# Eight-core attention block: columns of maxima by DMA for three groups, a later last projection, a second landing place for weights, other shares of the low parts, an interleaved end

## The chip, the cores and the metric

The kernel runs on all 8 cores of one Trainium2 chip. Each core takes one image of the batch of 8 and works alone: there is no traffic between cores. A core has TensorE (PE, matrix products into PSUM), VectorE (DVE), ScalarE (ACT), GpSimd (POOL) and SyncE (SP), which here only issues DMAs. The time is the device time of the slowest core in microseconds (us).

## What is computed

For each image x (768 channels, 32 x 32 = 1024 positions):

```python
xn = group_norm(x, 32 groups)                  # eps 1e-5
q, k, v = Wq @ xn, Wk @ xn, Wv @ xn            # 12 heads of 64 channels
attn = softmax(q^T k / 8, over the keys)       # 1024 x 1024 for each head
out = x + Wp @ (v @ attn^T)
```

Everything is float32. A product is made of three passes over numbers split in a high part (rounded for TensorE) and a low part (what rounding left): high x high, high x low, low x high. So nearly every operand needs a copy by ACT (its high part) and a subtraction by DVE or POOL (its low part).

## The kernel before

**Groups and steps.** Two heads share the 128 partitions, so there are 6 pairs of heads; each pair has two halves of 512 queries. That makes 12 groups g (0 to 11). A group has 8 steps, one for each 128 keys: 96 steps s in all, t = s % 8 is the place in the group. The order of the work is written out by hand: each engine walks over the same 96 steps and tables say what it does besides in which step; semaphores couple the engines.

**A step on TensorE.** `scores(s)` makes scores transposed (keys x queries, 4 products, line 461); `project_chunk` makes 4 or 5 of the 18 products of a projection n of q or k (24 projections, 4 chunks each, line 405), some 23 chunks ahead of the step; `maximum_unit` makes 2 products of high parts (line 439) from which DVE finds the row maxima of the next group; `weigh(s - 2)` weighs the values with the probabilities (2 products with the high parts, 2 with the low parts, line 478). In steps 79 to 95 the table `EARLY_AT` adds pieces of the output projection, 3 products each (`out_products`, line 490).

**A step on the others.** ACT computes exp twice from the same scores (`p` and, rounded, `p_hi`, lines 648 and 650), in two steps of each eight a projection's high parts, and now and then a piece of weights (`weights_hi`). POOL makes `p_lo = p - p_hi` (line 717), except in steps 86 to 95 (`LATE_LO`), where DVE makes it (line 853). DVE reduces the maxima (`half_max`, line 819), sums the probabilities (`parts`, line 847), and makes a projection's low parts 3 steps after its last chunk (line 812). Only three `p` and three `p_hi` exist, so exp of step s + 3 waits for all that reads those of step s.

**The maxima.** A group's negated maxima are used as one more contraction row of the scores, so scores(8g) waits with its second product for them (`top_in`). At t = 5 DVE joins the halves (`join_halves`, line 825), which gives 8 columns of 128 partitions; four 32 x 32 transposes (line 832) and a reduction to `turned` (line 839) make rows of them, and SP sends the rows with two DMAs (`send_maxima`, line 322).

**A group's end.** `take_low` (ACT) and `whole_heads` (DVE, line 858) take the values out of PSUM, the first product of the next group's `weigh` waits for that. DVE transposes and inverts the sums (`quads`, `compact`), SP stores them to DRAM (line 327) and reads them back spread over the partitions (line 334), POOL multiplies (`scale_heads`, line 727), ACT and POOL split the result (`split_hi`, line 665, and `split_lo`, line 731); the output projection reads the parts.

**Weights.** 18 pieces of 128 x 768 (12 of q and k, 6 of the output projection) come through one landing place, `raw_weights`, after the first four: SP waits for the low part of the piece before and then loads (`load_piece`, line 301). SP's queue is in order, so what is behind such a wait waits too.

**The end.** After step 95 TensorE makes what is left of 12 output tiles n (0 to 5 of the first half of the queries, 6 to 11 of the second); a tile is 18 products in 6 pieces kt of 3. Piece kt = 5 of tile 6 needs the last group's result. DVE adds x, SP stores.

## Time and profile before

| | |
|---|---|
| three runs | 467.64, 472.34, 471.77 us (median 471.77) |
| the profiled execution | 468.08 us |
| its span on the slowest core (core 5) | 466.5 us |
| spans of the eight cores | 462.1 to 466.5 us |
| busy: PE, DVE, POOL, ACT | 435.3, 362.8, 301.6, 287.4 us |

The span runs from the first to the last instruction of a core; the device time is 1.6 us longer. All rows below are of this one execution, and of core 5 where no other core is named. In rows of the timeline the first number is the start, the second how long the instruction (or the run of xN merged ones) lasted; what stands in brackets is the idle time of the engine before it and who ended it.

### The profile page before, as it was taken

What the parts mean: (1) busy time and instruction counts of PE and PEld (TensorE: products, weight loads), DVE (VectorE), ACT (ScalarE), POOL (GpSimd) and SP (SyncE); (2) the same over time, 40 slices, a digit from 0 to 9 for tenths busy, and PEclk for the clock granted to TensorE, in tenths of its full rate; (3) what the DMA queues carried; (4) which work ended last, traced back from release to release, by engine and by line L of the source; (5) the groups of instructions that cost most, each with busy time, mean ns of one, the idle gap of its engine ahead of it and who ended that gap; (6) DMA issues with size and microseconds to landing.
All of it is one profiled execution on the core that took longest, in us unless ns stands there. A gap on an engine that the chain in (4) does not pass through costs nothing.

```text
span 466.5 us, 7639 instructions; the slowest of 8 cores (462.1 to 466.5 us)
## 1 busy us (share of the span) xinstructions
PE 435.3 (93%) x1916; PEld 353.3 (76%) x1916; DVE 362.8 (78%) x501; ACT 287.4 (62%) x525; POOL 301.6 (65%) x147
## 2 busy tenths in 40 slices
PE   0899999999999999999999999999997998898897
PEld 0679999977777878777787877778774766576785
DVE  3667234069999999999999999999999988996311
ACT  1664311247777778768877777777788688855000
POOL 0646300037978879887897979987899899614400
PEclk9999999999999999999999999999999899999999
DMA  8573000012121211111121111112030111103561
GB/s 227 164 223 91 2 0 1 0 24 56 24 58 24 80 24 40 41 48 57 24 80 25 41 41 48 56 24 81 22 77 6 57 36 37 57 25 92 190 214 67
DMA packets 14488, 28.96 MB, mean 62 GB/s; under 512 B 2704, under 2 KB 2928, under 8 KB 14448
## 3 DMA queue, kind: packets, MB, share of 16 engines
q1 hardware_dynamic: 14448, 28.48, 21.8%
q8 instruction: 18, 0.29, 0.2%
q14 instruction: 22, 0.18, 0.1%
HBM read 18.94 MB, written 3.19 MB: 47 GB/s over the span
## 4 chain that ended last, share of the span: by engine, by line
PE 75%; DVE 9%; issue 6%; DMA 4%; ACT 3%; POOL 1%; SPq 1%; POOLq 0%; DVEq 0%; ACTq 0%
PE psum L405 18%; PE psum L478 16%; PE psum L461 15%; PE psum L422 11%; PE psum L439 9%; PE psum L490 7%; DVE parts L847 2%; DVE half_max L819 2%; DMA v<-in_x 2%; DMA recip_rows<-compact 1%; ACT p L648 1%; DVE p_lo L853 1%; ACT p_hi L650 1%; DVE stats L785 1%; DMA recip_all<-recip_rows 1%
## 5 line engine op out<-in xcount | busy, mean ns | idle before, releaser
L717 POOL TENSOR_TENSOR p_lo<-p,p_hi 128x1024 fp32r<-128x1024 f32 x86 | 205.9, 2404 | 45.3 <-ACT p_hi L650 45.2
L648 ACT ACTIVATE p<-psum 128x512 f32<-128x512 f32 x192 | 115.9, 604 | 73.0 <-PE psum L461 72.0
L819 DVE TENSOR_REDUCE half_max<-psum 128x2 f32<-128x1024 f32 x96 | 116.2, 1210 | 44.7 <-PE psum L439 42.9
L847 DVE TRANSPOSE_TENSOR_REDUCE parts<-p 128x32 f32<-128x1024 f32 x96 | 118.7, 1237 | 4.3 <-ACT p L648 2.1
L650 ACT ACTIVATE p_hi<-psum 128x512 fp32r<-128x512 f32 x192 | 116.6, 607 | 0.0
L405 PE MATMUL psum<-xn,w_parts 128*128 128x512 f32 x432 | 111.5, 390 | 0.8 <-DVE xn L805 0.8
L461 PE MATMUL psum<-q,k 128*128 128x512 f32 x384 | 107.2, 395 | 0.8 <-ACT p_hi L650 0.3
L405 PEld LDWEIGHTS psum<-xn,w_parts 128*128 128x128 f32 x432 | 81.0, 188 | 18.2 <-issue 1.2
L461 PEld LDWEIGHTS psum<-q,k 128*128 128x128 f32 x384 | 71.2, 189 | 21.2 <-issue 7.1
L478 PE MATMUL psum<-p_hi,v_parts 128*128 128x512 f32 x192 | 64.7, 398 | 2.0 <-DVE v L858 2.0
L439 PE MATMUL psum<-k,q 128*128 128x512 f32 (+1 forms) x192 | 59.6, 401 | 7.3 <-DVE half_max L819 6.0
L478 PE MATMUL psum<-p_lo,v_parts 128*128 128x512 f32 x192 | 63.9, 394 | 2.2 <-DVE p_lo L853 2.2
L439 PEld LDWEIGHTS psum<-k,q 128*128 128x128 f32 (+1 forms) x192 | 34.0, 188 | 19.7 <-issue 13.7
L478 PEld LDWEIGHTS psum<-p_hi,v_parts 128*128 128x128 f32 x192 | 35.8, 188 | 12.3 <-issue 5.3
L478 PEld LDWEIGHTS psum<-p_lo,v_parts 128*128 128x128 f32 x192 | 36.3, 189 | 11.1 <-issue 3.4
L721 POOL TENSOR_TENSOR v_parts<-v,v_parts 128x1024 fp32r<-128x1024 f32 x6 | 14.4, 2405 | 38.8 <-ACT v_parts L635 38.8
L712 POOL TENSOR_TENSOR w_parts<-raw_weights,w_parts 128x768 fp32r<-128x768 f32 x12 | 22.1, 1842 | 19.3 <-ACT w_parts L604 19.3
L686 ACT COPY v<-psum 128x384 f32<-128x384 f32 x16 | 7.7, 480 | 41.3 <-PE psum L422 41.2
L946 DVE TENSOR_TENSOR p<-psum,p 128x512 f32<-128x512 f32 x12 | 8.2, 692 | 26.7 <-PE psum L490 26.7
L422 PE MATMUL psum<-k,xn 128*128 128x384 f32 x128 | 27.1, 336 | 0.0
L731 POOL TENSOR_TENSOR xn<-v,xn 128x512 fp32r<-128x512 f32 x12 | 16.3, 1375 | 13.2 <-ACT xn L665 13.2
L422 PE MATMUL psum<-v_parts,xn 128*128 128x384 f32 x96 | 23.9, 334 | 0.0
(80 smaller groups left out, 450.2 us busy)
## 6 DMA issues: line engine op xcount, KB each, us to landing
raw_weights<-in_wqk SPq DMA_DIRECT2D x10, 384.0 KB, 3.4
v<-in_x SPq DMA_DIRECT2D x6, 512.0 KB, 9.3
k<-k SPq DMA_DIRECT2D x24, 128.0 KB, 2.3
q<-q SPq DMA_DIRECT2D x24, 128.0 KB, 2.3
recip_all<-recip_rows SPq DMA_DIRECT2D x24, 128.0 KB, 2.8
p<-in_x SPq DMA_DIRECT2D x12, 256.0 KB, 4.2
out<-p SPq DMA_DIRECT2D x12, 256.0 KB, 3.3
v<-in_wv SPq DMA_DIRECT2D x6, 384.0 KB, 3.4
```

Of the source, the lines that this page charges most:

```text
L405: mm = pe.matmul(psum[:, proj_bank(n), :], w_parts[w][:, wpart, kt * P:(kt + 1) * P], xn[:, xpart, kt, half * BANK:(half + 1) * BANK], sta ...
L422: mm = pe.matmul(psum[:, v_bank(j), 0:VC], xn[:, xpart, kt, tokens], wv_at(wpart, kt)[:, cols], start=(kt == 0 and (xpart, wpart) == PRODU ...
L439: mm = pe.matmul(banks[:, i, :], q[g % Q_SLOTS][rows_of, i, 0, t * P:(t + 1) * P], k[p % 2][rows_of, i, 0, h * BANK:(h + 1) * BANK], start ...
L461: mm = pe.matmul(psum[:, SCORES + i, :], k[p % 2][:, i, c, keys], q[g % Q_SLOTS][:, i, c, :], start=(c == 0), stop=(c == 1))
L478: mm = pe.matmul(psum[:, VALUES + i, :], v_parts[g // 2 % 2][:, t, 2 * i:2 * i + 2, :].rearrange("p f d -> p (f d)"), (p_hi, p_lo)[c][:, s ...
L490: mm = pe.matmul(psum[:, out_bank(n), :], wp_places[kt][wpart][:, ot * P:(ot + 1) * P], o_parts[:, opart, kt, half * BANK:(half + 1) * BAN ...
L648: act.activation(p32[:, s % P_SLOTS, place], psum[:, SCORES + i, :], ACT.Exp, scale=SCALE).then_inc(exp_done, 1)
L650: act.activation(p_hi[:, s % SPLITS, place], psum[:, SCORES + i, :], ACT.Exp, scale=SCALE).then_inc(p_hi_done, 1)
L712: pool.tensor_tensor(piece_to(r, 1), raw[raw_slot(r)], f32(piece_to(r, 0)), ALU.subtract).then_inc(w_lo_done, 1)
L717: pool.tensor_tensor(p_lo[:, s % SPLITS, :], p32[:, s % P_SLOTS, :], f32(p_hi[:, s % SPLITS, :]), ALU.subtract).then_inc(p_lo_done, 1)
L819: dve.tensor_reduce(half_max[:, :, u // 2, u % 2], banks, AX.X, ALU.max, negate=True).then_inc(max_done, 1)
L847: dve.tensor_reduce(parts[:, t, :], p32[:, s % P_SLOTS, :].rearrange("p (c j) -> p c j", j=SQUARE), AX.X, ALU.add, apply_transpose=True).t ...
```

## The change

1. For groups 9, 10 and 11 (`BY_DMA = 9`) the four transposes and the reduction to `turned` are left out. DVE joins the halves into `neg_columns`, and SP sends its 8 columns with 8 DMAs of 128 elements of 4 bytes, each from 128 partitions into one (`send_columns`).
2. The last projection (n = 23, the queries of group 11) is made in steps 73 to 76 and not in 69 to 72 (`DEFER = 4`), and its low part in step 77. Steps 69 to 72 have no chunk. The first maxima product of group 11 takes high parts alone.
3. Weight pieces 15 and 17 land in the last slot of `v32`, which is free by then. Pieces from 15 on are loaded 3 steps ahead, and 16 and 17 wait for one piece less. Piece 13 is used in step 77 and not in 75.
4. In each step SP now sends maxima before it stores and spreads the reciprocals, and loads weights last.
5. DVE makes `p_lo` in steps 84, 86, 88, 90 and 95; POOL makes it in all others. The last group's sums (of group 10) are turned, inverted and used one step later.
6. Early output pieces (2, 0) and (3, 0) change places with (0, 2) and (1, 2). At the end pieces 0 to 4 of tiles 6 and 7 come first, then the two pieces 5.

```diff
+    DEFER = 4
+    PROJ_STEPS = 4 * NPROJ - CHUNKS_BEFORE + DEFER
-    QUADS_AT, RECIP_AT, SCALE_AT = ([early] * (G - 1) + [late] for early, late in ((4, 1), (5, 2), (7, 5)))
+    QUADS_AT, RECIP_AT, SCALE_AT = ([early] * (G - 1) + [late] for early, late in ((4, 2), (5, 3), (7, 6)))
+    LAST_LO_AT = 77
+    BY_DMA = 9
+    TOP_DMAS = [2] * BY_DMA + [2 * QT] * (G - BY_DMA)
-    PIECE_AT |= {68: 12, 75: 13, 81: 14, 84: 15, 87: 16, 90: 17}
-    LOAD_BEFORE = 2
-    LATE_LO = tuple(range(86, 96))
+    PIECE_AT |= {68: 12, 77: 13, 81: 14, 84: 15, 87: 16, 90: 17}
+    LOAD_BEFORE = {r: 3 if r > 14 else 2 for r in range(PIECES)}
+    LOAD_AT = {s - LOAD_BEFORE[r]: r for s, r in PIECE_AT.items()}
+    SECOND = (15, 17)
+    LATE_LO = (84, 86, 88, 90, 95)
-    EARLY_AT = {79: ((0, 0),), 80: ((1, 0),), 81: ((0, 1),), 82: ((1, 1),), 85: ((0, 2),), 86: ((1, 2),), 87: ((2, 0),), 88: ((3, 0),),
+    EARLY_AT = {79: ((0, 0),), 80: ((1, 0),), 81: ((0, 1),), 82: ((1, 1),), 85: ((2, 0),), 86: ((3, 0),), 87: ((0, 2),), 88: ((1, 2),),
...
+        def chunk_at(s):
+            if 0 <= s < PROJ_STEPS - 2 * DEFER:
+                return s + CHUNKS_BEFORE
+            return s + CHUNKS_BEFORE - DEFER if PROJ_STEPS - DEFER <= s < PROJ_STEPS else None
...
             def load_piece(r):
-                wait(sp, w_lo_done, r - 1 if r <= FIRST_PIECES else r)
+                wait(sp, w_lo_done, r - 1 if r <= FIRST_PIECES or r > SECOND[0] else r)
+                if r == SECOND[0]:
+                    sp.wait_ge(v_lo_done, NP)
...
+            def send_columns(g):
+                sp.wait_ge(joined, g + 1)
+                for i in range(2):
+                    row = OTHER[i].start
+                    for t in range(QT):
+                        sp.dma_start(f32(q[g % Q_SLOTS][row:row + 1, i, 1, t * P:(t + 1) * P]).rearrange("a (n e) -> a n e", e=1),
+                                     f32(neg_columns[g % 2][:, i * QT + t:i * QT + t + 1])).then_inc(top_in, 16)
...
             for s in range(STEPS):
                 g, t = s // MT, s % MT
-                if s + LOAD_BEFORE in PIECE_AT:
-                    load_piece(PIECE_AT[s + LOAD_BEFORE])
                 if completed(s - 1) is not None:
                     copy_hi(completed(s - 1))
+                if g + 1 < G and t == JOIN_AT:
+                    send_maxima(g + 1) if g + 1 < BY_DMA else send_columns(g + 1)
                 if g > 0 and t == RECIP_AT[g]:
                     store_recip(g - 1)
                 if g > 0 and t == RECIP_AT[g] + 1:
                     spread_recip(g - 1)
-                if g + 1 < G and t == JOIN_AT:
-                    send_maxima(g + 1)
+                if s in LOAD_AT:
+                    load_piece(LOAD_AT[s])
...
-            for n in range(len(OUTS)):
+            for n in range(KT):
+                out_products(n, KT - 1)
+
+            for n in (KT, KT + 1):
                 wait(pe, y_done, n - len(OUT_BANKS) + 1)
-                for kt in range(KT - 1 if n < KT else 0, KT):
+                for kt in range(KT - 1):
+                    out_products(n, kt)
+            for n in (KT, KT + 1):
+                out_products(n, KT - 1)
...
             def join_halves(g):
                 dve.wait_ge(max_done, (g + 1) * UNITS)
-                wait(dve, flips, TURNS * g)
-                dve.tensor_reduce(neg_max[:, 0:2 * QT].rearrange("p (i t) -> p i t", i=2), half_max[:], AX.X, ALU.min).then_inc(joined, 1)
+                if g < BY_DMA:
+                    wait(dve, flips, TURNS * g)
+                    place = neg_max[:, 0:2 * QT]
+                else:
+                    place = neg_columns[g % 2][:]
+                dve.tensor_reduce(place.rearrange("p (i t) -> p i t", i=2), half_max[:], AX.X, ALU.min).then_inc(joined, 1)
```

How it moves instructions is seen at three places. The first is TensorE in steps 70 to 72; before, a row of projection products (from `xn` and `w_parts`) stands behind each row of scores (from `q` and `k`):

```order
538 L461 MATMUL psum<-q,k 128x512 x4
539 L405 MATMUL psum<-xn,w_parts 128x512 x5
540 L439 MATMUL psum<-k,q 128x512 x2
541 L478 MATMUL psum<-p_hi,v_parts 128x512 x2
542 L478 MATMUL psum<-p_lo,v_parts 128x512 x2
543 L461 MATMUL psum<-q,k 128x512 x4
544 L405 MATMUL psum<-xn,w_parts 128x512 x4
```

and now:

```order
537 L487 MATMUL psum<-q,k 128x512 x4
538 L465 MATMUL psum<-k,q 128x512 x2
539 L504 MATMUL psum<-p_hi,v_parts 128x512 x2
540 L504 MATMUL psum<-p_lo,v_parts 128x512 x2
541 L487 MATMUL psum<-q,k 128x512 x4
```

The 18 products have moved four steps down. The second place is DVE in steps 84 to 86; before:

```order
322 L847 TENSOR_REDUCE parts<-p 128x32
323 L874 TENSOR_REDUCE compact<-quads 32x32
324 L825 TENSOR_REDUCE neg_max<-half_max 128x8
325 L878 RECIPROCAL compact<-compact 32x32
326 L832 STREAM_TRANSPOSE flipped<-neg_max 32x32 x4
327 L847 TENSOR_REDUCE parts<-p 128x32
328 L839 TENSOR_REDUCE turned<-flipped 8x128
329 L847 TENSOR_REDUCE parts<-p 128x32
330 L853 TENSOR_TENSOR p_lo<-p,p_hi 128x1024
```

and now:

```order
318 L886 TENSOR_REDUCE parts<-p 128x32
319 L913 TENSOR_REDUCE compact<-quads 32x32
320 L892 TENSOR_TENSOR p_lo<-p,p_hi 128x1024
321 L864 TENSOR_REDUCE neg_columns<-half_max 128x8
322 L917 RECIPROCAL compact<-compact 32x32
323 L886 TENSOR_REDUCE parts<-p 128x32 x2
324 L892 TENSOR_TENSOR p_lo<-p,p_hi 128x1024
```

The transposes are gone, and the low part of step 84 stands ahead of the join of group 11's maxima. The third place is SP in steps 79 to 89; before, three loads of weights, each with its wait, stand ahead of the store of reciprocals and of the maxima:

```order
70 L301 DMA raw_weights<-in_wp 128x768 x3
71 L327 DMA recip_rows<-compact 32x32
72 L322 DMA q<-turned 1x4x128 x2
73 L334 DMA recip_all<-recip_rows 64x512 x2
74 L301 DMA raw_weights<-in_wp 128x768
```

and now:

```order
70 L319 DMA raw_weights<-in_wp 128x768
71 L319 DMA v<-in_wp 128x768
72 L319 DMA raw_weights<-in_wp 128x768
73 L339 DMA q<-neg_columns 1x128x1 x8
74 L353 DMA recip_rows<-compact 32x32
75 L360 DMA recip_all<-recip_rows 64x512 x2
76 L319 DMA v<-in_wp 128x768
```

The columns come first, and the store of the reciprocals is behind eight issues.

## Rows read from the trace of the kernel before

**Rows 1.** The page's list of busy time: share of the span, instructions
```profile
PE 435.3 (93%) x1916; PEld 353.3 (76%) x1916; DVE 362.8 (78%) x501; ACT 287.4 (62%) x525; POOL 301.6 (65%) x147
```
**Rows 2.** Busy time by windows: PE, PEld, DVE, ACT, POOL, clock, DMA
```profile
310.10:337.26 27.16, 26.88 (x117) 21.46 (x116) 25.87 (x36) 20.62 (x39) 22.89 (x11) 1.00 0.17 45
...
347.04:364.75 17.71, 13.82 (x51) 9.39 (x50) 17.24 (x23) 13.35 (x26) 16.83 (x9) 0.95 0.08 21
...
398.18:419.50 21.32, 18.63 (x80) 14.32 (x79) 20.75 (x23) 15.03 (x29) 7.79 (x5) 1.00 0.11 34
```
**Rows 3.** Timeline of DVE, steps 69 and 70
```profile
338.52 0.88 DVE L832 STREAM_TRANSPOSE flipped<-neg_max 32x32 f32<-32x32 f32 x4
339.44 1.25 DVE L847 TRANSPOSE_TENSOR_REDUCE parts<-p 128x32 f32<-128x1024 f32 x1
340.61 0.23 DVE L839 TENSOR_REDUCE turned<-flipped 8x128 fp32r<-8x128 f32 x1
340.77 1.20 DVE L819 TENSOR_REDUCE half_max<-psum 128x2 f32<-128x1024 f32 x1
```
**Rows 4.** Timeline of PE: waits from step 85 on, scores of steps 88, 89
```profile
388.28 0.94 PE L490 MATMUL psum<-xn,k 128*128 128x512 f32 x3 [1.19 <-POOL xn L731]
...
395.35 1.38 PE L461 MATMUL psum<-q,k 128*128 128x512 f32 x4
...
398.18 1.09 PE L461 MATMUL psum<-q,k 128*128 128x512 f32 x4
...
404.46 0.47 PE L478 MATMUL psum<-p_hi,v_parts 128*128 128x512 f32 x1 [1.97 <-DVE v L858]
...
408.70 0.71 PE L478 MATMUL psum<-p_lo,v_parts 128*128 128x512 f32 x2 [0.73 <-DVE p_lo L853]
...
425.40 0.47 PE L478 MATMUL psum<-p_lo,v_parts 128*128 128x512 f32 x1 [1.47 <-DVE p_lo L853]
...
441.93 0.94 PE L490 MATMUL psum<-xn,v_parts 128*128 128x512 f32 x3 [1.30 <-POOL xn L731]
```
**Rows 5.** Timeline of POOL, steps 78 to 86
```profile
368.18 2.40 POOL L717 TENSOR_TENSOR p_lo<-p,p_hi 128x1024 fp32r<-128x1024 f32 x1 [1.54 <-ACT p_hi L650]
...
382.12 4.79 POOL L717 TENSOR_TENSOR p_lo<-p,p_hi 128x1024 fp32r<-128x1024 f32 x2
386.84 1.30 POOL L731 TENSOR_TENSOR xn<-v,xn 128x512 fp32r<-128x512 f32 x1
...
390.43 1.87 POOL L712 TENSOR_TENSOR k<-raw_weights,k 128x768 fp32r<-128x768 f32 x1
392.22 2.44 POOL L717 TENSOR_TENSOR p_lo<-p,p_hi 128x1024 fp32r<-128x1024 f32 x1
394.58 1.31 POOL L731 TENSOR_TENSOR xn<-v,xn 128x512 fp32r<-128x512 f32 x1
```
**Rows 6.** Timeline of DVE, steps 84 to 90
```profile
388.37 0.34 DVE L874 TENSOR_REDUCE compact<-quads 32x32 f32<-32x128 f32 x1
...
393.55 3.42 DVE L853 TENSOR_TENSOR p_lo<-p,p_hi 128x1024 fp32r<-128x1024 f32 x1
...
401.61 1.18 DVE L853 TENSOR_TENSOR p_lo<-p,p_hi 128x1024 fp32r<-128x1024 f32 x1
```
**Rows 7.** Timeline of core 0, DVE and POOL, step 86
```profile
392.92 2.20 DVE L853 TENSOR_TENSOR p_lo<-p,p_hi 128x1024 fp32r<-128x1024 f32 x1
...
393.99 2.28 POOL L731 TENSOR_TENSOR xn<-v,xn 128x512 fp32r<-128x512 f32 x1
```
**Rows 8.** Timeline of SP: maxima of group 11, first loads at the end
```profile
393.26 1.31 SPq L322 DMA_DIRECT2D q<-turned  x2
...
425.39 2.69 SPq L343 DMA_DIRECT2D p<-in_x  x6
```
**Rows 9.** The page's DMA issues: count, KB each, us to landing
```profile
recip_rows<-compact SPq DMA_DIRECT2D x12, 4.0 KB, 1.4
```
**Rows 10.** Spans of two cores
```profile
core 0: 463.8 us, clock 0.996
core 5: 466.5 us, clock 0.995
```

More of the change, by code:

```diff
@@ L136, in build @@
         flipped = sb("flipped", [SQUARE, P])
+        neg_columns = [sb(f"neg_columns{s}", [P, 2 * QT], F32R) for s in range(2)]
         turned = [sb(f"turned{s}", [2 * QT, P], F32R) for s in range(2)]
@@ L173, in raw_slot, with landed @@
         def raw_slot(r):
-            return r % 2 if r < FIRST_PIECES else 0
+            return r % 2 if r < FIRST_PIECES else 2 if r in SECOND else 0
+        def landed(r):
+            return 1 + sum(raw_slot(m) == raw_slot(r) for m in range(r))
         def wait_p_lo(eng, n):
@@ L227, in build @@
         avg_here = sem("avg_here")
-        raw_in = [sem(f"raw_in{s}") for s in range(2)]
+        raw_in = [sem(f"raw_in{s}") for s in range(3)]
         wv_in = [sem(f"wv_in{kt}") for kt in range(KT)]
@@ L925, in _ @@
                     maxima_rows(g + 1)
-                if completed(s - LO_AFTER) is not None:
+                if completed(s - LO_AFTER) is not None and completed(s - LO_AFTER) < NPROJ - 1:
                     projected_lo(completed(s - LO_AFTER))
+                if s == LAST_LO_AT:
+                    projected_lo(NPROJ - 1)
                 if g > 0 and t == QUADS_AT[g]:
```

26 lines of the change are left out of this document (14 added, 12 removed).

## Prediction

> **What bounds the kernel now.** I read the busy list first: PE is busy for 435.3 of 466.5 us, DVE for 362.8 [rows 1]. That is an average over stages, so I read the windows next. In the steady stretch of eight steps (310.10 to 337.26) PE is busy for 26.88 of 27.16 us with 117 products, 0.23 us each, and DVE for 25.87 [rows 2]: two engines are nearly full, and PE sets the pace. When the projections are used up (347.04 to 364.75, steps 73 to 77) DVE takes over: 17.24 of 17.71 us, PE 13.82 for 51 products. In steps 89 to 95 DVE is busy for 20.75 of 21.32 us, while POOL has work for only 7.79. Last I read PE's waits from step 85 on [rows 4]: 1.19 us for a split by POOL, 1.97 for `whole_heads`, 0.73 and 1.47 for low parts by DVE, and 1.30 at 441.93 for the last group's split. What the change can win lies after step 69; before that it only reorders SP.
>
> **Reordered SP, steps 0 to 68: nothing.** The maxima now go ahead of the store of the reciprocals, so that the values reach POOL later by two issues and one landing (1.3 us [rows 8], 1.4 [rows 9]), some 1 to 3 us. POOL is busy for 22.89 of 27.16 us there [rows 2], and what it makes is read two steps later. If that cover were gone, PE would wait up to 3 us in each group.
>
> **Steps 69 to 79: 2.1 us won.** The transposes take DVE from 338.52 to 339.44 and the reduction from 340.61 to 340.77 [rows 3]: 1.08 us for a group. DVE has no idle time there, so that groups 9 and 10 give back 2 x 1.08. PE must be able to follow: the 18 deferred products make 69 in steps 73 to 77, 15.9 us, less than the 17.71 - 1.1 = 16.6 us that DVE needs for these steps. Steps 69 to 72 lose them, and there DVE alone sets the pace. Moving the low part of projection 23 moves 1.4 us of DVE's work and removes none. Between here and step 84 PE and DVE keep the 2.1 us.
>
> POOL does not keep up. Its idle 1.54 us at 368.18 [rows 5] are partly used up by weight piece 13, now in step 77, so it is only about 1.4 us earlier, and from there it has work without a gap: the low part of step 83 ends at 386.86 - 1.4 = 385.5, the split at 386.8, piece 15 (no low part of step 84 stands ahead of it now) at 388.6, the low part of step 85 at 391.0, the next split at 392.3, with the durations of [rows 5].
>
> **Steps 84 to 88: a new chain.** DVE comes to the low part of step 84 at 388.64 - 2.1 = 386.6 (end of `compact` in [rows 6]). Such a subtraction takes 1.1 to 1.18 us alone (401.61 in [rows 6]), but the one at 393.55 took 3.42: it ended 1.08 us after POOL's split had ended (394.58 + 1.31 [rows 5]). So DVE stands still until POOL's two instructions are over. On core 0 the same pair went the other way: DVE's took 2.20, and POOL's split was stretched to 2.28 [rows 7]. Four more cores read like core 0, two like core 5. Who gets the turn between two instructions of POOL is thus open, and it is drawn anew in each. Behind this subtraction on DVE stand the join of group 11's maxima, then on SP eight column DMAs, then scores(88).
>
> The columns' price no row shows. An issue takes 0.45 us (six loads in 2.69) to 0.65 (two rows of maxima in 1.31) [rows 8]; a landing takes 1.4 us after the issue [rows 9] to 1.9: scores(88) took 1.38 us instead of 1.09 [rows 4], so it waited 0.3 us, until 395.8, for the maxima whose second issue began at 393.9. Sum from the join's end: 0.15 + 7 issues + a landing, 4.7 to 6.6 us; I take 5.0, nearest to the loads, which also read 128 partitions. With 1.1 us for the subtraction, 0.15 for the join and 0.7 for the three products behind the wait, scores(88) ends at the turn's time + 6.95. Before it ended at 396.7.
>
> - turn at 386.8: 393.8, 3.0 us earlier than before
> - turn at 388.6: 395.6, 1.2 earlier
> - turn at 391.0: 398.0, 1.2 later
> - turn at 392.3: 399.3, 2.5 later
>
> The time is that of the slowest of eight cores (core 5 lost its turn and has 466.5 us, core 0 won it and has 463.8 [rows 10]), so a good draw must fall on all that are late. I take the third line: **1.2 us lost** against before, the 2.1 us included. In groups 9 and 10 the same 5 us end about 2 us before scores(80), and PE has slack at scores(72) because DVE sets the pace.
>
> **Steps 88 to 95: 3.4 us won.** From the end of scores(88), 396.7, to the start of the end stage, 426.2 (425.40 and the last products of `weigh`), PE has 107 products, 24.6 us; before, the stretch took 29.5. The 4.9 us between are the waits of 1.97, 0.73 and 1.47 and smaller ones. DVE's eight subtractions in these steps become three, and reciprocals and quads stand later. POOL, busy for 7.79 of 21.32 us [rows 2], has room there for the four more of 2.4 us (steps 89, 91, 92, 93) and makes that of step 94 just after. I leave 1.5 us: `whole_heads` still follows `take_low` (some 0.6), and the low part of step 95 still follows its `parts` (0.45: scores, exp, sums and subtraction in a row). The loads of pieces 15 to 17 have no wait near the path any more; what is late next is POOL.
>
> **The end: 1.3 us won.** The wait at 441.93 [rows 4] gets 15 more products ahead of it, 3.4 us, and is gone. The chain behind it (stores, loads, scale, splits) starts with step 95 as before, so it moves with it.
>
> **Sum**, against the profiled execution's 468.08 us: + 1.2 - 3.4 - 1.3 = -3.5, **464.6 us**. The median of the three runs shown is 471.77, 0.8% above that execution, the fastest is 467.64; I forecast for runs like the profiled one and the fastest. About 1%, here 4.7 us, is what a measurement of this kernel can tell from no change, and the forecast lies within it.
>
> **Rivals.**
>
> *A. The waiting DVE always goes first.* Turn at 386.8 or 388.6 in each core: 3.0 or 1.2 won in place of 1.2 lost, 460.4 or 462.2 us. For it: core 0 and its four like. Against it: core 5, whose DVE had waited for 1 us when POOL's split began and still came second. The Trainium skill has a rule for this case (SBUF — State Buffer, "Who interferes with whom"): a VectorE instruction with two SBUF inputs and a GpSimd one that reads SBUF exclude each other, and the one issued first has the port for its whole length. By that rule the waiting subtraction is ahead of all that POOL issues later, on every core, and the time is the 460.4 above; core 5's rows contradict it, core 0's agree.
>
> *B. DVE loses more turns.* The fourth line (2.5 lost), and the same draw again for the low parts of steps 86 and 90, whose late end holds up `weigh` by up to 1.5 us: 465.9 to 467.4 us. For it: POOL's new shares make its work gapless in these steps, so there are more draws.
>
> *C. The columns are dear; the slower side.* A column writes 128 pieces of 4 bytes into one partition. If each takes e longer than the 0.45 us assumed, group 11 pays 8e, and groups 9 and 10 8e less their slack of about 2 us each. Against the 3.5 us won, the change is no gain from e = 0.3 us, and 1% slower from e = 0.5, that is 0.95 us a column; at 1.5 us a column it costs 8.4 + 6.4 + 6.4 - 3.5 = 17.7, 486 us. For it: nothing like it stands in the trace. Against it: a store with 32 short rows issues and lands in 1.4 us. A page of the Trainium skill speaks against the change here (DMA: Bandwidth & Descriptors, "Rules for kernel authors"): a last dimension that is not contiguous becomes a descriptor per element, and it says to rearrange. [...]
>
> *D. The change does less than it says*: the deferred projection is late for the maxima of group 11 (step 77), whose first product waits for its high parts. They end about 1 us before DVE is free for them, so at most 1 us: 465.6.
>
> **Chances.** The forecast 0.35 (463.6 to 465.6), A 0.28, B 0.22, C 0.10, D 0.05. Faster by over 1% (below 463.4): A and a tenth more for better issues, 0.39. Slower by over 1% (above 472.8): most of C, 0.09. Within: 0.52. The range reaches from A's better case to beyond B, 460.4 to 469.5 us, and leaves out the rest of C and the tail of A.
>
> **What would show it.** DVE's half-maxima of step 78 at about 365.1 (2.1 us early); the low part of step 84 on DVE longer than 1.2 us, and on which side of POOL's instructions it ends; the first column's issue to the start of the second product of scores(88), 5 us; from scores(88) to the end stage about 26 us; no wait for the last split. If the columns' issues come more than 0.65 us apart, or PE waits at scores(72) or (80), the working is wrong where I took the loads for their like. If DVE's subtractions never exceed 2.3 us, A holds.

## The result, and the profile after

The changed kernel takes 472.72 us in the median of 20 runs, the kernel before 470.47 beside it: **1.0048 [1.0031, 1.0066]**. It is 0.5% slower, where the forecast of 464.6 against 468.08 (0.9926) said 0.7% faster; 472.72 lies above the range, too. On the chips of the second and fourth set below one die was granted only about 0.97 of the clock, in the kernel before as in the others, so ratios are compared closely only within a set. The slowest core of the profiled execution is core 6; core 5 was it before.

The page's span and list of busy time, to be read against [rows 1] (share of the span, instructions):

```profile
span 472.3 us, 7634 instructions; the slowest of 8 cores (466.5 to 472.3 us)
...
PE 437.8 (93%) x1916; PEld 354.5 (75%) x1916; DVE 354.6 (75%) x481; ACT 287.4 (61%) x525; POOL 313.5 (66%) x152
```

The change did what its text says: DVE has 20 instructions and 8 us less, POOL five low parts more. PE has the same 1916 products but is busy for 2.5 us longer, so some products were slower, and the rest of the time is idle. Who PE waited for, on core 6 (us in total, times, longest):

```profile
PE psum L487 <- DMA q<-neg_columns: 4.9, 2, 4.2
...
PE psum L504 <- DVE p_lo L892: 3.0, 2, 2.5
PE psum L504 <- POOL p_lo L752: 1.8, 1, 1.8
...
PE psum L504 <- DVE v L897: 0.5, 1, 0.5
...
PE psum L465 <- DMA q<-q: 0.4, 1, 0.4
```

Of the old waits in [rows 4] those for `whole_heads` (1.97) and for the low parts of steps 89 and 95 (0.73, 1.47) have shrunk to 0.5 and 0.42, and that of 1.30 at the end is gone. In their place stand 4.9 us for columns and 2.5 for the low part of step 84. The 0.4 us for `q<-q` come from the deferred projection (its copied high parts, step 77). The chain at group 11, core 6, timelines of DVE, POOL, SP and PE (start, length, engine, line, out<-in, in brackets idle time before and its releaser):

```profile
390.72 5.19 DVE L892 TENSOR_TENSOR p_lo<-p,p_hi 128x1024 fp32r<-128x1024 f32 x1
395.83 0.16 DVE L864 TENSOR_REDUCE neg_columns<-half_max 128x8 fp32r<-128x16 f32 x1
```
```profile
390.67 1.83 POOL L747 TENSOR_TENSOR k<-v,k 128x768 fp32r<-128x768 f32 x1
392.47 2.35 POOL L752 TENSOR_TENSOR p_lo<-p,p_hi 128x1024 fp32r<-128x1024 f32 x1
394.79 2.27 POOL L766 TENSOR_TENSOR xn<-v,xn 128x512 fp32r<-128x512 f32 x1
```
```profile
396.06 6.05 SPq L339 DMA_DIRECT2D q<-neg_columns  x8
```
```profile
397.27 0.60 SPq L339 DMA_DIRECT2D q<-neg_columns  x1
397.92 1.60 SPq L339 DMA_DIRECT2D q<-neg_columns  x1
```
```profile
396.05 0.71 PE L504 MATMUL psum<-p_lo,v_parts 128*128 128x512 f32 x2 [2.55 <-DVE p_lo L892]
...
403.69 1.62 PE L487 MATMUL psum<-q,k 128*128 128x512 f32 x3 [4.17 <-DMA q<-neg_columns]
405.11 1.48 PE L516 MATMUL psum<-xn,k 128*128 128x512 f32 x3
```

DVE's subtraction starts while POOL is at weight piece 15, lets POOL's next low part pass, and ends 1.1 us after that; POOL's split, begun in its turn, is stretched to 2.27. The last two rows of SP are the third and fourth of the eight issues by themselves. The eight take 6.05 us: seven of them 0.5 to 0.6 each, the fourth 1.60. The second product of scores(88) starts 7.86 us after the join began. Then three products take 1.48 us instead of 0.84: this window says why (us, busy time and count of PE, PEld, DVE, ACT, POOL, granted clock, DMA share, GB/s):

```profile
403.69:409.80 6.11, 6.11 (x16) 4.81 (x17) 3.42 (x2) 2.34 (x5) 1.29 (x2) 0.57 0.36 107
```

After the stall PE runs at about half its clock (granted 0.57 in this window, so mostly 1.2 GHz and not 2.4): 16 products in 6.11 us, 3.7 at the 0.23 of [rows 2], so the stall cost 4.2 us and 2.4 more behind it.

Group 9 is the other place. SP, POOL and PE on core 6:

```profile
336.72 5.03 SPq L339 DMA_DIRECT2D q<-neg_columns  x8
341.86 0.53 SPq L353 DMA_DIRECT2D recip_rows<-compact  x1
345.20 1.14 SPq L360 DMA_DIRECT2D recip_all<-recip_rows  x2
```
```profile
350.10 1.29 POOL L762 TENSOR_TENSOR v<-v,recip_all 128x512 f32<-128x512 f32 x1 [3.24 <-DMA recip_all<-recip_rows]
```
```profile
343.31 0.93 PE L487 MATMUL psum<-q,k 128*128 128x512 f32 x3 [0.71 <-DMA q<-neg_columns]
...
353.86 0.47 PE L504 MATMUL psum<-p_lo,v_parts 128*128 128x512 f32 x1 [1.81 <-POOL p_lo L752]
...
354.83 1.91 PE L487 MATMUL psum<-q,k 128*128 128x512 f32 x4
```

The store of reciprocals leaves 5.3 us after the join and then needs 3.3 us until the spread can go, not the 1.4 of [rows 9]. POOL stands idle 3.24 us for it, its low part is late, PE waits 1.81 us and makes four products in 1.91 us (granted clock 0.59 from 353.86 to 358.04). The cores differ: four wait 0.4 to 1.8 us for this low part, and at scores(72) five wait 1.6 to 2.1 us for the columns and three 0.7.

The 3.3 us are not the columns' doing. `u_col11`, an experiment below, sends group 9's maxima as two rows, and its store leaves at the same time after the join and lands after 3.1 to 3.5 us in all eight cores; SP, POOL and PE of core 5:

```profile
343.39 1.33 SPq L348 DMA_DIRECT2D q<-turned  x2
344.81 0.40 SPq L353 DMA_DIRECT2D recip_rows<-compact  x1
348.30 1.14 SPq L360 DMA_DIRECT2D recip_all<-recip_rows  x2
```
```profile
353.34 1.29 POOL L762 TENSOR_TENSOR v<-v,recip_all 128x512 f32<-128x512 f32 x1 [3.48 <-DMA recip_all<-recip_rows]
```
```profile
357.08 0.47 PE L504 MATMUL psum<-p_lo,v_parts 128*128 128x512 f32 x1 [2.15 <-POOL p_lo L752]
```

What comes together with both, the late landing here and the issue of 1.60 us above, is a DMA packet of 8 or 16 KB on the queues that the page of the profile lists apart:

```profile
q8 instruction: 18, 0.29, 0.3%
q14 instruction: 22, 0.18, 0.1%
```

On core 6 such a packet is in flight from 342.83 for 1.22 us and from 398.02 for 1.12. Over all cores of the 18 profiles of this case: of the 1216 column issues 70 took 0.78 to 1.90 us, each with such a packet in flight during it, and none of the 992 without one took over 0.75. Of the 288 stores of groups 9 and 10, 79 had one in flight 0.5 to 1.4 us after their issue, and 63 of these took over 2 us to land; of the other 209 four did. No experiment moved these packets alone, so this cause is read from the coincidence.

### The profile page after: what moved, and what is told of

Read it like the earlier page. It is cut to its first block, busy times and chain, and to the rows that moved or that the text cites. A ratio compares the mean times of both kernels' runs of the same rounds, so it can differ in the third digit from the quotient of the medians.

```text
span 472.3 us, 7634 instructions; the slowest of 8 cores (466.5 to 472.3 us)
## 1 busy us (share of the span) xinstructions
PE 437.8 (93%) x1916; PEld 354.5 (75%) x1916; DVE 354.6 (75%) x481; ACT 287.4 (61%) x525; POOL 313.5 (66%) x152
## 2 busy tenths in 40 slices
DMA packets 17896, 28.96 MB, mean 61 GB/s; under 512 B 6136, under 2 KB 6336, under 8 KB 17856
## 4 chain that ended last, share of the span: by engine, by line
PE 73%; DVE 10%; issue 7%; DMA 3%; ACT 2%; SPq 2%; POOL 1%; DVEq 0%; ACTq 0%; POOLq 0%
PE psum L431 16%; PE psum L504 14%; PE psum L487 14%; PE psum L448 11%; PE psum L516 10%; PE psum L465 8%; DVE parts L886 2%; DVE half_max L854 2%; SPq L339 2%; DMA v<-in_x 1%; DVE stats L820 1%; ACT p L683 1%; DMA recip_all<-recip_rows 1%; DVE k L847 1%; DVE quads L908 1%
## 5 line engine op out<-in xcount | busy, mean ns | idle before, releaser
L752 POOL TENSOR_TENSOR p_lo<-p,p_hi 128x1024 fp32r<-128x1024 f32 x91 | 218.3, 2410 | 48.7 <-ACT p_hi L685 48.5
L487 PE MATMUL psum<-q,k 128*128 128x512 f32 x384 | 109.5, 400 | 5.7 <-DMA q<-neg_columns 4.9
L448 PE MATMUL psum<-k,xn 128*128 128x384 f32 x128 | 27.1, 336 | 0.0
L987 DVE TENSOR_TENSOR p<-psum,p 128x512 f32<-128x512 f32 x12 | 8.0, 689 | 25.3 <-PE psum L516 24.4
L762 POOL TENSOR_TENSOR v<-v,recip_all 128x512 f32<-128x512 f32 x12 | 15.6, 1297 | 14.9 <-DMA recip_all<-recip_rows 14.9
```

What stands on the lines that cost most here:

```text
L448: mm = pe.matmul(psum[:, v_bank(j), 0:VC], xn[:, xpart, kt, tokens], wv_at(wpart, kt)[:, cols], start=(kt == 0 and (xpart, wpart) == PRODU ...
L487: mm = pe.matmul(psum[:, SCORES + i, :], k[p % 2][:, i, c, keys], q[g % Q_SLOTS][:, i, c, :], start=(c == 0), stop=(c == 1))
L752: pool.tensor_tensor(p_lo[:, s % SPLITS, :], p32[:, s % P_SLOTS, :], f32(p_hi[:, s % SPLITS, :]), ALU.subtract).then_inc(p_lo_done, 1)
```

## The experiments

Sixteen runs were made in four sets; the kernels of a set, and the kernel before beside them, ran on the same chip. Where the expectations say cold products, they mean products at half the clock. The table's last three columns cut the end of the program at three marks read from each core's timelines: the join of group 10, the join of group 11, and PE's product behind its last wait for DVE's low part (step 95). Ranges are over the eight cores of the profiled execution.

| kernel | ratio | join 10 to join 11 | join 11 to last wait | to the end |
|---|---|---|---|---|
| before | 1 | 25.1 to 25.2 | 34.4 to 36.8 | 39.6 to 41.9 |
| changed | 1.0048 | 27.9 to 32.4 | 34.1 to 36.9 | 39.5 to 39.6 |
| u_rows | 0.9943 | 28.8 to 31.6 | 32.2 | 39.6 to 39.7 |
| u_recip | 1.0122 | 27.2 to 32.4 | 36.2 to 37.7 | 39.5 to 39.6 |
| u_lo84 | 1.0059 | 26.0 to 26.1 | 38.3 to 40.2 | 39.5 to 39.7 |
| d_tail | 0.9957 | 25.1 to 25.4 | 34.4 to 37.0 | 39.5 to 39.6 |
| d_share | 0.9885 | 26.9 to 29.9 | 32.2 | 39.5 to 39.8 |
| r_now2 | 0.9857 | 26.2 to 27.7 | 32.2 to 32.4 | 39.5 to 39.6 |
| r_86 | 0.9973 | 25.1 to 25.9 | 33.0 to 36.7 | 39.5 to 39.7 |
| r_c910 | 0.9877 | 27.1 to 29.2 | 31.8 to 32.1 | 39.5 to 39.8 |
| b_cols2 | 1.0142 | 25.3 to 26.9 | 39.1 to 41.6 | 40.5 to 41.5 |

**Undo one part each, or do one alone (first set).** Without columns (`u_rows`):

```diff
-    BY_DMA = 9
+    BY_DMA = 12
```

> The changed kernel, but all groups turn their maxima on DVE and send two rows (no columns). Theory 1 and 2: DVE works 1.1 us more in each of groups 9 to 11, but from the join to scores(88) it takes some 5 us and not 7 to 8, and the reciprocals go behind two issues only: 1 to 3 us faster than the changed kernel. Rival (columns are worth what they cost, and the low part of step 84 on DVE is the whole loss): 2 us slower than the changed kernel, from DVE's extra work in groups 9 and 10.

0.9943 [0.9923, 0.9962], 467.68 us: 5 us below the changed kernel. PE's wait at scores(88) is at most 1.5 us and the stretch behind the join is 32.2 in each: the new shares work as soon as the columns are gone. Taking the columns out takes the whole loss away, and more of it than the 1 to 3 us expected.

Reciprocals ahead of the columns (`u_recip`):

```diff
+                if g > 0 and t == RECIP_AT[g] and g + 1 >= BY_DMA:
+                    store_recip(g - 1)
                 if g + 1 < G and t == JOIN_AT:
                     send_maxima(g + 1) if g + 1 < BY_DMA else send_columns(g + 1)
-                if g > 0 and t == RECIP_AT[g]:
+                if g > 0 and t == RECIP_AT[g] and g + 1 < BY_DMA:
                     store_recip(g - 1)
```

> The changed kernel, but in groups 9 to 11 SP stores the reciprocals ahead of the eight columns, as before the change. Theory 1 (two separate losses: reciprocals behind columns make POOL's scale late, and so the low part of step 72; and the columns take 7 us on the chain to scores(88)): the wait of TensorE for POOL's low part at step 74 (1.81 us on core 6) and the stall of POOL for the reciprocals (3.24 us) go; the join of group 10 comes 1 to 3 us earlier on the late cores; 1 to 2 us faster than the changed kernel, near the kernel before. Theory 2 (only the chain of step 84, DVE's turn and the columns, costs): no change, since the columns come one issue later (0.4 us). Theory 3 (DVE's port turns alone): no change.

1.0122 [1.0089, 1.0155]: worse by 0.7%, so my theory fell. What it named did happen: the store went first and landed in 1.3 to 1.4 us, POOL's stall in group 9 shrank to at most 1.34 us, and no core's PE waited over 0.4 us for POOL there. But the columns left 1.0 us after the join and not 0.2, and PE waited 2.2 to 3.0 us at scores(72), where the changed kernel has 0.7 to 2.1; SP and PE of core 1:

```profile
338.46 0.33 SPq L353 DMA_DIRECT2D recip_rows<-compact  x1
338.88 4.92 SPq L339 DMA_DIRECT2D q<-neg_columns  x8
344.29 1.66 SPq L360 DMA_DIRECT2D recip_all<-recip_rows  x2
```
```profile
346.87 0.95 PE L489 MATMUL psum<-q,k 128*128 128x512 f32 x3 [2.90 <-DMA q<-neg_columns]
347.63 1.04 PE L467 MATMUL psum<-k,q 128*128 128x512 f32 x2
```

Here the join was at 337.88, so that the columns took 9.0 us, and PE waits 2.9 us at scores(72), where I had counted on slack. Neither order on SP is good: the columns alone fill its queue for 5 us.

POOL makes the low part of step 84 (`u_lo84`):

```diff
-    LATE_LO = (84, 86, 88, 90, 95)
+    LATE_LO = (86, 88, 90, 95)
```

> The changed kernel, but POOL makes the low part of step 84 too, so that DVE's join of group 11 does not stand behind a subtraction that waits for POOL. Theory 1 and 2: the join comes 5 us earlier on most cores, the columns' 7 us then end near the moment scores(88) is due, the two waits of 2.6 and 2.1 to 4.2 us at steps 86 and 88 shrink to about 2 in sum; 3 to 5 us faster than the changed kernel, 0.993 to 0.998 of the kernel before. Rival: POOL is the bound in these steps, its low parts of 84 and 85 and weight piece 15 come 2.4 us later and hold up TensorE as long; no change.

1.0059 [1.0041, 1.0077], as the changed kernel, and not the 3 to 5 us faster that was expected. The join of group 11 comes 26.0 us after that of group 10, 5 us earlier than in most cores of the changed kernel, and all of it is given back by the next subtraction (8.7 to 10.1 us in the eight cores); DVE and POOL of core 0:

```profile
392.86 10.00 DVE L892 TENSOR_TENSOR p_lo<-p,p_hi 128x1024 fp32r<-128x1024 f32 x1
```
```profile
392.85 2.39 POOL L752 TENSOR_TENSOR p_lo<-p,p_hi 128x1024 fp32r<-128x1024 f32 x1
395.18 1.28 POOL L766 TENSOR_TENSOR xn<-v,xn 128x512 fp32r<-128x512 f32 x1
396.42 2.38 POOL L752 TENSOR_TENSOR p_lo<-p,p_hi 128x1024 fp32r<-128x1024 f32 x1
398.76 1.80 POOL L747 TENSOR_TENSOR q<-raw_weights,q 128x768 fp32r<-128x768 f32 x1
400.52 1.26 POOL L762 TENSOR_TENSOR v<-v,recip_all 128x512 f32<-128x512 f32 x1
```

DVE stood still for five instructions of POOL, four of which began after its own. By the Trainium skill (SBUF — State Buffer, "Who interferes with whom") the one issued first holds the port for its whole length; the waiting DVE was passed over four times, so these rows contradict the rule for a DVE that waits.

The end alone, in the kernel before (`d_tail`; the diff is that of `out_products` in the section on the change):

> The kernel before, with the interleaved end alone. All theories: the wait of 0.7 to 2.0 us for the last group's split is gone, nothing else moves: 0.996 to 0.998 of the kernel before. If it shows no gain, the 1.3 us of the prediction were not there to win.

0.9957 [0.9934, 0.998], 1.9 us. The last column of the table shows it: 39.5 to 39.6 in every core, where before two cores had 39.6 and 39.9 and the others 40.6 to 41.9.

**Which columns, which shares (second set).** The kernel before took 474.78 us here. Columns for group 11 alone (`u_col11`, `BY_DMA = 11`):

> The changed kernel with columns for group 11 alone (BY_DMA = 11): groups 9 and 10 go by transposes and rows again. With no columns at all the ratio to the kernel before was 0.9943, with all three groups 1.005: the columns lose about 5 us. Theory 1: the loss is shared. Group 11 pays 7.7 us from the join to the second product of scores(88) and the cold products behind it (about 3 us), groups 9 and 10 pay with late reciprocals, a late low part of step 72 and the cold products behind that (about 2 us). Then the ratio is 0.999 to 1.002. Rival 2: only group 11's chain is on the path: ratio 1.003 to 1.006, as the change. Rival 3: only groups 9 and 10 lose, as the changed end stage takes in what group 11 loses: 0.993 to 0.996. In the trace, under theory 1, PE's wait of 3 to 4 us at scores(88) stays and those of 0.7 at scores(72) and 1.8 at step 72's low part are gone.

1.0047 [1.0013, 1.0081], the same as with all three groups: rival 2. PE waits 2.8 to 3.9 us at scores(88) in the eight cores. With the other parts around it group 11 makes the loss. The rest of what the changed kernel loses in group 9 is there without columns, too: POOL stands idle 1.7 to 3.5 us for the reciprocals in the eight cores, and PE waits up to 2.15 us for the low part behind it (the rows of core 5 above).

Only the columns, in the kernel before (`b_cols`, run again as `b_cols2` in the fourth set, since the first time gave no interval): `send_columns`, `neg_columns` and the join as in the change, all else of before.

> The kernel before with only the columns for groups 9, 10 and 11: SP's order (loads, store of reciprocals, then maxima), the low parts' shares, the last projection and the end are those of before. Theory 1: the columns' own chain costs wherever they stand, 7 to 9 us from the join to the landing. The changed kernel with the store of reciprocals ahead of the columns had 1.0122 where the one without columns had 0.9943, 1.8% apart; the same here gives 1.010 to 1.018. Rival 2: the columns cost only in company of the other parts (the low part of step 84 ahead of the join, the order on SP); in the kernel before they give back DVE's 1.08 us per group and the ratio is 0.995 to 1.003.

> The kernel before with only the columns for groups 9, 10 and 11, once more: on the first chip no run had both dies at the same clock, so there was no interval. In that profile the cores of the undisturbed die had 40.6 to 41.5 us from the join of group 11 to the end stage (before 34.4 to 36.8). Theory 1: the columns cost 4 to 6 us in this kernel too, a ratio of 1.008 to 1.014. Rival 2: they cost less here, since nothing else of the change is in their way: 1.000 to 1.004.

481.91 us against 474.78 the first time; **1.0142 [1.0106, 1.0177]** the second, at the upper end of theory 1. The columns lose in either company, and in this one SP's loads stand in front of those of group 11. Core 3, SP and PE:

```profile
392.83 0.33 SPq L304 DMA_DIRECT2D raw_weights<-in_wp  x1
393.25 0.38 SPq L338 DMA_DIRECT2D recip_rows<-compact  x1
393.73 5.90 SPq L324 DMA_DIRECT2D q<-neg_columns  x8
```
```profile
401.25 1.62 PE L472 MATMUL psum<-q,k 128*128 128x512 f32 x3 [4.88 <-DMA q<-neg_columns]
```

The join was at 389.25; the first column went 4.5 us later, behind a load. The two rows of maxima in [rows 8] had left at 393.26, too, but only for 1.31 us.

The changed kernel without columns, and then also without the deferral (`r_now`; the last low part and weight piece 13 in step 75) or with the low parts of before (`r_lo`):

```diff
-    DEFER = 4
+    DEFER = 0
```
```diff
-    QUADS_AT, RECIP_AT, SCALE_AT = ([early] * (G - 1) + [late] for early, late in ((4, 2), (5, 3), (7, 6)))
+    QUADS_AT, RECIP_AT, SCALE_AT = ([early] * (G - 1) + [late] for early, late in ((4, 1), (5, 2), (7, 5)))
-    LATE_LO = (84, 86, 88, 90, 95)
+    LATE_LO = tuple(range(86, 96))
```

> The changed kernel without columns (all groups by rows, 0.9943) and without the deferral: the last projection is made in steps 69 to 72, its low part in step 75, weight piece 13 is used in step 75. Theory 1: moving 18 products and one subtraction four steps only moves work between two stretches in which DVE and PE are both nearly full, so it is worth nothing without the columns: 0.993 to 0.996. Rival 2: it fills PE where DVE set the pace (steps 73 to 77, PE 13.8 of 17.7 us), and is worth 1 to 2.5 us, so that without it the ratio is 0.996 to 1.000. Rival 3: it costs, because the high parts come late for the maxima of group 11: 0.989 to 0.992.

> The changed kernel without columns (0.9943) and with the low parts of before: DVE makes those of steps 86 to 95, POOL all others, and the last group's sums are turned, inverted and used one step earlier, as before. The prediction gave the new shares most of 3.4 us (0.7%). Theory 1: they are worth that as soon as the columns are gone: without them 0.999 to 1.002. Rival 2: they are worth nothing, because the low part of step 84 waits behind POOL for 1.5 to 5 us in each core and delays the join, which takes back what the waits of steps 88 to 95 no longer cost: 0.993 to 0.996. Rival 3: they lose, and this kernel is the fastest of all, below 0.991.

`r_now` 0.9922 [0.9888, 0.9955], `r_lo` 1.0041 [1.001, 1.0072]. `r_now` lies between theory 1 and rival 3: the deferral gives nothing. Against `u_rows` (0.9943, another chip), which differs from `r_lo` in the shares alone, the new shares are worth 1.0%, and against `r_defer` (the same kernel as `u_rows`, 0.9951 on a third chip) 0.9%: somewhat more than theory 1 of `r_lo` said. With the old shares DVE's ten subtractions have to get past POOL again, 5.6 to 5.7 us for that of step 86 in four cores, 2.6 in two and 1.7 in two, and the stretch behind the join spreads from 33.2 to 39.5.

**The good parts together (third set).** The kernel before with the new end and the new shares (`d_share`), `r_now` again (`r_now2`), the same with POOL making the low part of step 84 (`r_86`), and with columns for groups 9 and 10 alone (`r_c910`):

> The kernel before with two parts of the change: the interleaved end (alone 0.9957) and the new shares of the low parts (DVE in steps 84, 86, 88, 90 and 95, the last group's sums one step later). Without columns the new shares moved the changed kernel from 1.0041 to 0.9943. Theory 1: the shares shorten the stretch from the join of group 11's maxima to the end stage from 35 to 37 us to about 32 in this kernel too, and the low part of step 84 ahead of the join costs 1.5 to 4 us of it again: ratio 0.990 to 0.994. Rival 2: all of it is taken back by the low part of step 84: 0.995 to 0.998, as with the end alone. Rival 3: the shares need SP's new order or the second landing place for weights, without which POOL or SP comes late: 0.998 or more.

> The changed kernel without columns and without the deferral once more, beside the other three: the same instructions as in the run that gave 0.9922 [0.9888, 0.9955]. Theory: 0.990 to 0.995, which makes the order on SP, the second landing place and the early pieces worth nothing beside d_share. Rival: those parts cost 1 us or more, and d_share is faster by 0.2% or more.

> The changed kernel without columns and deferral, and POOL makes the low part of step 84 too (DVE: 86, 88, 90, 95). Theory 1: what DVE's subtraction pays is set by how long POOL has work without a gap, not by the step: the join of group 11 comes 1.5 to 5 us earlier (25 to 26 us after that of group 10), and the low part of step 86 then waits 5 to 10 us for POOL, and PE for it: ratio 0.995 to 1.002. Rival 2: the low part of step 84 was the dear one, as it stood ahead of the join: without it 0.986 to 0.990, 2 to 3 us under the kernel with it.

> The changed kernel without the deferral and with columns for groups 9 and 10 alone; group 11 goes by rows. With columns in 9 to 11 and in 11 alone the changed kernel had nearly the same ratio (1.0048 and 1.0047), so groups 9 and 10 gained what they lost. Theory 1: 1.08 us of DVE's work per group is won and 1 to 2 us lost by reciprocals that are late behind the columns and by cold products: within 0.2% of the kernel without columns, 0.991 to 0.995. Rival 2: in these groups the columns lose where the projection's products stand in steps 69 to 72 (PE has no slack at scores(72)): 0.996 to 1.002. Rival 3: they win their 2.1 us: 0.987 to 0.990.

0.9885 [0.9847, 0.9923], **0.9857 [0.982, 0.9893]**, 0.9973 [0.9942, 1.0003], 0.9877 [0.9831, 0.9923]. So the shares give 0.7% beyond the end's 0.4% (`d_tail`, another chip) in the kernel before, too (somewhat more than theory 1 said). `r_now2` is below the 0.990 to 0.995 expected, and its instructions gave 0.9922 before and 0.9934 in the fourth set: the same kernel differs by 0.8% between chips, which is as much as most parts are worth. The order on SP and the second landing place add at most a little: 0.3%, with overlapping intervals. `r_86` shows what the low part of step 84 buys: the joins are 25.1 to 25.9 apart as before, but behind them PE waits for POOL, 2.36 us in core 2, followed by products at half the clock (granted 0.50 from 397.5 to 399.5):

```profile
397.50 1.19 PE L504 MATMUL psum<-p_lo,v_parts 128*128 128x512 f32 x2 [2.36 <-POOL p_lo L752]
398.49 1.05 PE L487 MATMUL psum<-q,k 128*128 128x512 f32 x2
```

The price is as theory 1 had it, but here the subtraction of step 86 took only 1.6 to 3.4 us and no 5 to 10; this profile (467.17) was the best of its runs (471.15 in the median), so what the others paid was not seen. In `r_c910` DVE is rid of 1.08 us in groups 9 and 10, and the joins 9 and 10 are still 26.5 to 27.0 us apart (26.5 before): the ratio falls in rival 3's range, but beside `r_now2` nothing was won.

`r_now2` beats both kernels: 465.24 us. The chain at scores(88) there, DVE, SP and PE of core 1:

```profile
389.45 2.36 DVE L892 TENSOR_TENSOR p_lo<-p,p_hi 128x1024 fp32r<-128x1024 f32 x1
391.73 0.16 DVE L864 TENSOR_REDUCE neg_max<-half_max 128x8 f32<-128x16 f32 x1
...
392.07 0.89 DVE L871 STREAM_TRANSPOSE flipped<-neg_max 32x32 f32<-32x32 f32 x4
```
```profile
394.46 1.30 SPq L348 DMA_DIRECT2D q<-turned  x2
```
```profile
396.92 0.93 PE L487 MATMUL psum<-q,k 128*128 128x512 f32 x3 [1.47 <-DMA q<-turned]
397.69 0.84 PE L516 MATMUL psum<-xn,k 128*128 128x512 f32 x3
```

From the join to the product it takes 5.2 us by transposes and two rows, here and in `u_rows`, and 7.3 to 7.9 by columns in the eight cores of the changed kernel. The three products behind a wait of 1.47 take 0.84 us, at the full clock.

**Columns and deferral priced on one chip (fourth set).** Three kernels beside each other: `r_now3` (the base), `r_c11` (it with columns for group 11) and `r_defer` (it with the deferral, the same kernel as `u_rows`).

> The changed kernel without columns and without the deferral, as the base that the other three of this chip are compared with. 0.984 to 0.992, by its two earlier runs (0.9922 and 0.9857).

> The changed kernel without the deferral and with columns for group 11 alone: beside the kernel without columns and deferral (0.9857 on another chip) this is the price of group 11's columns by themselves. Theory 1: PE waits 3 to 4 us at scores(88) and makes 2 us of cold products behind it, where rows cost 0.3 to 1.5 us: 3.5 to 5.5 us slower than that kernel, ratio 0.993 to 0.998. Rival 2: the dear columns were the deferral's doing (both stand between the joins of groups 10 and 11), and without it they cost under 1.5 us: 0.986 to 0.989.

> The changed kernel without columns but with the deferral (0.9943 on another chip), now beside the same kernel without it. Theory 1: the deferral moves 1 to 1.7 us from the stretch between the joins of groups 9 and 10 to that between 10 and 11 and is worth nothing by itself, but it moves DVE's low part of step 84 against POOL's work, so that it loses more turns there (up to 4.8 us and not 2.4): 1 to 4 us slower, ratio 0.988 to 0.994. Rival 2: the difference between 0.9943 and 0.9857 is one of the chips, and here both are within 0.2%.

0.9934 [0.9899, 0.9969] (0.984 to 0.992 was expected), 0.9993 [0.9966, 1.0019], 0.9951 [0.9904, 0.9999]. The spans of cores 0 to 3 show the parts apart from the clock (granted 0.973 to 0.977 in cores 4 to 7 of all three):

| kernel | spans of cores 0 to 3 | join 10 to 11 | join 11 to last wait |
|---|---|---|---|
| r_now3 | 462.4 to 462.6 | 26.5 to 27.7 | 32.2 to 32.4 |
| r_defer | 462.9 to 466.2 | 28.8 to 31.2 | 32.2 |
| r_c11 | 464.2 to 469.7 | 26.3 to 30.2 | 34.2 to 36.8 |
| b_cols2 | 470.7 to 474.7 | 25.3 to 26.7 | 40.7 to 41.6 |

Group 11's columns alone cost 0.6% by the runs (2.8 us, a little under theory 1's band), and 1.7 to 7.2 us in these cores. The deferral costs 0.5 to 3.8 us in these four cores of one execution; by the runs it costs 0.2%, with intervals that overlap, so the cost itself is likely and not shown. It takes up to 1.7 us off the stretch between joins 9 and 10 and puts them between joins 10 and 11, and core 2's 466.2 comes with a subtraction of 4.33 us in step 84. The traces show where it is paid. From join 9 to the half-maxima of step 81 it takes 38.3 to 38.5 us in all 24 cores of the three profiles without the deferral and columns (`r_now`, `r_now2`, `r_now3`), 38.5 to 40.7 in `r_defer` and 38.4 to 41.7 in `u_rows`. The late cores are of two kinds. In some the low part behind the late reciprocals came late in step 74, and PE waited 0.9 to 2.4 us; in `r_now3` the store lands about as late (2.9 to 3.6 us) in seven of eight cores and costs nothing there. In others products at half the clock follow a wait in step 78, as in core 1 of `r_defer` (granted clock 0.60 from 369.1 to 372.5):

```profile
364.53 0.70 PE L465 MATMUL psum<-k,q 128*128 128x512 f32 x2 [0.72 <-DMA q<-q]
...
369.12 0.70 PE L465 MATMUL psum<-k,q 128*128 128x512 f32 x2 [2.06 <-DVE half_max L854]
```

The first wait is for the high parts of the deferred projection, the second for DVE, which makes its low part (1.40 us) ahead of the next half-maxima. Core 0 has the same two waits (0.72 and 2.07) and the full clock behind them (1.00).

That the deferral makes DVE lose more turns is not shown: one of the eight subtractions of `r_defer` and two of `u_rows` exceed 4 us, and one of the 24 in the three runs without it.

## Why the prediction was wrong

The step that failed is the price of the columns. The forecast put 5.0 us from the join to the second product of scores(88) and nothing for groups 9 and 10; it took 7.3 to 7.9 us there, PE waited 0.7 to 2.1 us at scores(72), where slack was assumed, and the slow products behind the waits stand in no term. Without the columns the same kernel has 0.9943, near the 0.9926 forecast, though not by the same terms. By the prediction's steps, on core 6:

- **Reordered SP: nothing.** Right for steps 0 to 68: the half-maxima of step 69 start at 336.95, 0.5 us before those of the kernel before. Wrong for group 9, and not for the columns' sake: with rows or with columns the store leaves 5.3 us after the join (0.6 before the change), and where it also lands late (3.1 to 3.5 us in all cores of `u_col11`, 3.3 here) POOL runs dry, for 3.24 us here. The cover that the step counted on had the landing at 1.4 us, the median; group 11's own store in the kernel before took 2.8 to 3.3. The text had the consequence ("If that cover were gone, PE would wait up to 3 us in each group").
- **Steps 69 to 79: 2.1 won.** Failed. The half-maxima of step 78 start at 368.74, 3.6 us after the 365.1 forecast. The step took DVE's freed time as PE's gain on the ground of "slack at scores(72)"; there was none: 0.71 us of wait there, 1.81 behind the late reciprocals, the half clock after it, and 0.39 and 0.68 in steps 77 and 78 behind the deferred projection. `r_c910` shows the same without the deferral: 2 x 1.08 us less work and no time won.
- **Steps 84 to 88.** The mechanism held, the terms did not. I forecast the end of scores(88) at 398.0; it came at 405.3. DVE reached the low part at 390.72 and not at 386.6 (4.1 late, from the step above), yet in the same third turn, behind the low part that follows piece 15, so its end is 395.9 in place of 392.1 (3.8 late). From the join to the second product it took 7.86 us in place of 5.15 (2.7), and three products took 1.62 us in place of 0.7 (0.9). These are the 7.3 us. The mis-sized terms are both of the columns': seven issues at 0.45 us each, "nearest to the loads", 3.2 us, where the last of the eight began 5.5 us after the first (0.64 apart, and once 1.65), and a landing of 1.4 to 1.9, where the product began 2.2 us after the last issue. The row that was nearer was the 0.65 of the two rows of maxima, also small pieces into one partition; 7 x 0.65 and 1.9 gave the upper bound, 6.6, still too low.
- **Rival C** was the right one in kind, but its threshold was off: it let the change lose only from 0.75 us a column on, where they took 0.61 to 0.64 in groups 9 and 10 and 0.68 to 0.77 in group 11. It left out the clock. The stall of 4.17 us was followed by 5.7 us of products at 1.2 GHz and that of 1.81 by 3.4 us of them, though that of 2.55 at 396.05 by none. The rule of the Trainium skill that spoke against the change (DMA: Bandwidth & Descriptors, "Rules for kernel authors") is borne out in direction: 3408 packets more (17896, 14488 before), and 0.6 to 1.4% lost by columns.
- **Who gets the turn.** The forecast took the third turn; five of eight cores had it (5.2 us), two the fourth (6.45 us), one the first (1.86). Rival A, in which the waiting DVE always goes first, is refuted. Rival B's mechanism, more draws because POOL is gapless, is what `u_lo84` and `r_lo` show.
- **Steps 88 to 95: 3.4 won.** The waits shrank as said. The stretch took 28.2 us (405.3 to 433.54) where 29.5 less 3.4 is 26.1. Of the 2.1 between, 1.5 are the first 13 products (4.49 us for 3.0, granted clock 0.59); PE was idle for 1.0 where 1.5 was left, and the remaining 1.1 of slower products and small stalls is not attributed. Without columns it comes out: joins to last wait 32.2, where before had 34.4 to 36.8.
- **The end: 1.3 won.** Right: 1.5 in the trace (433.54 to 472.3 after 426.2 to 466.5), 1.9 by the runs of `d_tail`, which is within its interval.
- **Rival D** (the deferral late for the maxima) did show, in the size that it names, at most 1 us: 0.39 to 0.75 us of wait for the high parts in the eight cores. What the deferral costs beyond that the prediction put at nothing: the wait for DVE behind it, half-clock products in some cores, and the slack in steps 69 to 76 that had hidden the late reciprocals (`r_defer`, up to 2.4 us; here 38.0 to 41.0 us from join 9 to the half-maxima of step 81, where the kernel before had 38.4 to 38.5 and the forecast 2.1 less).

The parts do not simply add: the end -0.4%, the shares -0.7%, SP's order and landing place -0.3%, group 11's columns +0.6%, those of groups 9 and 10 +0.2%, the deferral +0.2% make -0.4%, and the change measured +0.5%. In company of the deferral the columns cost 1.05% (0.9943 to 1.0048) and not 0.8. What remains, some 0.6%, is not attributed. The parts come from different chips, and one and the same kernel (`r_now`, `r_now2`, `r_now3`) gave 0.9922, 0.9857 and 0.9934 on three of them, so the remainder is no larger than that spread.

## What to carry to other kernels

Saving an engine's work by DMAs pays only if the chain from the last input to the landing gets no longer: here the chain took 7.3 to 7.9 us and not 5.2, to save 1.08 us of DVE. Cost a DMA that replaces an instruction by its issues on the queue and by what stands behind them in that queue, and add the slow products that follow every stall of the matrix engine that it makes. If a change has six parts, time each alone: four of these together made the kernel 0.7 to 1.4% faster, and the columns, with the deferral's waits at most a little, hid it. A median landing time hides the late ones: look at the issue that your chain hangs on.

## What the runs showed of the hardware

- Column DMAs (128 x 4 bytes into one partition) go out on SP's queue 0.61 to 0.64 us apart; an issue during which a packet of the instruction queues was in flight took up to 1.90 us (70 of 1216 took 0.78 or more, all of them with such a packet). A 4 KB store took 1.4 us to land, and 3.1 to 3.5 in all cores of `u_col11` at group 9, with two rows ahead of it.
- A DVE subtraction that waits for POOL can be passed over by four further POOL instructions: 10.00 us for 1.17 us of work. In the changed kernel the one of step 84 took 5.2 us on five cores, 6.45 on two and 1.86 on one.
- After idle times of 4.17 and 1.81 us on core 6 of the changed kernel PE's products took 0.42 us and not 0.23 (granted clock 0.57 and 0.59); after those of 2.55 there, of 1.47 in `r_now2` and of 1.81 in core 7 of `u_rows` they did not (granted clock 1.00). In `r_defer` a wait of 2.06 us in core 1 was followed by a granted clock of 0.60 and one of 2.07 in core 0 by 1.00: the length of the wait alone does not tell.
